# Four groups of value products at one place in a two-layer attention and mixture-of-experts kernel

## The chip, the cores and the metric

The kernel runs on one core of a Trainium2 chip. The metric is the device time of one execution in microseconds (us). The engines of the core are TensorE (PE), VectorE (DVE), ScalarE (ACT), GpSimd (POOL) and SyncE (SP, which issues most DMAs). Each has its own queue of instructions, worked off in order, and waits on semaphores for the others. PE writes its products into PSUM banks of 128 x 512 floats; the other engines read them from there and so free the bank.

## The reference

Four stages in a row, each `x = x + layernorm(stage(layernorm(x)))` on x of 4 x 512 x 256: an attention with rotated queries and keys, a mixture of 8 experts with capacity (top 2), a second attention without rotation, and a mixture of 8 experts and a shared one that is computed densely. The change touches the attentions alone. Their core, with 16 heads of 16 dimensions, is

```
scores = einsum('bshd,bthd->bhst', q, k) * scale
scores = where(tril, scores, -inf)
probs  = softmax(scores)
out    = einsum('bhst,bthd->bshd', probs, v)
return out @ wo + bo          # the first layer also adds the residual
```

## The kernel before

One program runs all stages on one core. `attention_phase` is called once for each attention layer (`rope` is true for the first). Its work goes in 16 steps: 4 batches of 4 groups of 4 heads. The loop over T runs 18 times and has 11 slots s in each turn. In turn T the queue of PE holds, interleaved slot by slot:

- the score units of step T (`max_unit`, L901): scores with the queries on the partitions, 4 heads in blocks of 128 queries, into one of 3 banks `ps_a` (matmul L913). DVE masks them and takes their row maxima (L1174).
- the probability units of step T-1 (`prob_unit`, L921): the scores a second time, with the keys on the partitions, into one of 2 banks `ps_b` (L932). Unit k stands at slot k + 3 (`prob_at`, `LAG`), the last two at slots 0 and 1 of the next turn. ACT takes the exponential into the SBUF tile `probs` (L858), which has 10 units of 128 x 512; POOL sets the masked part of the diagonal blocks to zero (L523). The row maxima are part of the product: PE transposes them (`less`, L943, the fill named "nm", at s = 1) into a bank of `ps_m`, ACT casts them into 8 rows of `q_st` (L727), and unit 0 needs that. In the second layer `q_st` is in two tiles, so there are two casts (`Q_TILES` is 2), and unit 2 needs the second one.
- the value products of step T-2 (`pv`, L947, matmul L953): probabilities times values, 4 heads side by side in strips of 32 columns, into the one bank `ps_pv`. Group j holds the products with keys of block j: 512, 384, 256 and 128 columns wide for j = 0 to 3. A group is four matmuls, and the profile counts two rows for each (8 for a group). Groups 0, 1 and 3 are issued by `values_of_old` (L1034): in the first layer together at s = 2, in the second at s = 1 with score unit 2 between group 0 and group 1. Group 2 follows at s = 5. ACT copies `ps_pv` to SBUF at s = 6 (L867).
- "fills" (`misc_plan`, L220): all else that PE does for the layer, each a short piece that goes into one of two banks `ps_m` in turn: transposes of the normalised input ("yt"), projections ("pr", "v"), transposes of the products ("otr", "ot"), the output ("out"), and in the first layer the routing of the experts ("rt", "lg", "rk"). The plan gives each a start and a "done" slot, at which ACT or DVE empties the bank: `early` starts at s = 3, `middle` at 6, `late` at 10, to be emptied at s = 1 of the next turn in the first layer and at s = 0 in the second. In the first layer DVE also rotates what a projection left (L1134).

With 2 banks a fill waits until the last but one fill's bank has been emptied. The number of score units ahead of DVE is bounded by 3 banks, that of probability units ahead of ACT by 2.

## Time and profile before

| what | us |
|---|---|
| median of 3 runs | 1017.89 |
| lowest, highest | 1015.88, 1021.38 |
| profiled execution | 1018.96 |
| its span in the profile | 1017.2 |

| engine | busy us | share of the span |
|---|---|---|
| DVE | 599.2 | 59% |
| ACT | 487.2 | 48% |
| POOL | 435.1 | 43% |

The profile is of one execution; its times count from the start of the span. Its page gives busy times by engine and by group of instructions; the trace behind it also answers what each engine did in a stretch (the timeline), what it waited for, and how busy the engines were and which TensorE clock was granted in a window. The first attention layer lies from about 31 to 260 us, the second from about 577 to 810 us. A row of a timeline joins neighbouring instructions of one line: start, time until the end of the last, engine, line, operation, result <- operands, count, and in brackets the idle time before it and what ended it. Matmuls are pipelined, so a row's time overlaps the next row; the cost of a row is read from its start to the next row's start.

### The profile page before, as it was taken

The numbers are of one execution on the slowest core, as the hardware profiler recorded it, in microseconds if no ns is written. First come the engines' busy times: TensorE is split into PE (matmuls) and PEld (weight loads), VectorE is DVE, ScalarE is ACT, GpSimd is POOL, SyncE is SP. The second block draws the span as 40 slices with busy tenths as digits, with TensorE's granted clock in tenths as the row PEclk, the third lists the DMA queues.
The fourth block names the chain that finished last, engine by engine and source line by source line (L and its number), as shares of the span: only waits on it lengthen the run. The fifth ranks groups of instructions, "written<-read, shape, count | busy, mean of one in ns | idle before, by whom it ended". The sixth has DMA issues, their size and how long they took to land. (4 is left out here: it accounts for less than half of the span.)

```text
span 1017.2 us, 17058 instructions
## 1 busy us (share of the span) xinstructions
PE 932.5 (92%) x5692; PEld 730.7 (72%) x5692; DVE 599.2 (59%) x1939; ACT 487.2 (48%) x874; POOL 435.1 (43%) x411
## 2 busy tenths in 40 slices
PE   7899999988789999999992899999999779999997
PEld 5566767665589999999992556565666458888886
DVE  5677787877524444444443787786686235453535
ACT  6356666555204444333445165766666444343432
POOL 5453443425733223323335554555353544634333
PEclk9899999888889999999996999999999789999999
DMA  5443122201232332333104672533421010202111
GB/s 195 148 166 140 63 93 75 73 16 42 79 138 89 118 134 104 123 134 132 43 36 135 201 243 89 178 108 124 151 63 32 1 53 1 95 22 94 62 54 42
DMA packets 51965, 98.90 MB, mean 97 GB/s; under 512 B 7579, under 2 KB 23835, under 8 KB 51766
## 3 DMA queue, kind: packets, MB, share of 16 engines
q1 hardware_dynamic: 48822, 89.62, 25.7%
q0 software_dynamic: 3072, 8.39, 2.6%
q8 instruction: 37, 0.61, 0.2%
q14 instruction: 34, 0.28, 0.1%
HBM read 61.63 MB, written 36.36 MB: 96 GB/s over the span
## 5 line engine op out<-in xcount | busy, mean ns | idle before, releaser
L858 ACT ACTIVATE a_probs<-a_ps_b 128x512 f32<-128x512 f32 x320 | 187.3, 602 | 113.1 <-PE a_ps_b L932 109.8
L1174 DVE CUSTOM_DVE_ANT_0 a_masked_s<-a_ps_a,a_mask_f 128x512 f32<-128x512 f32 (+1 forms) x256 | 153.3, 620 | 77.4 <-PE a_ps_a L913 73.3
L913 PE MATMUL a_ps_a<-a_k_st,a_q_st 96*128 96x384 f32 (+2 forms) x368 | 180.2, 501 | 7.5 <-DVE a_nmax L1174 4.0
L932 PE MATMUL a_ps_b<-a_q_st,a_k_st 104*128 104x384 f32 (+3 forms) x512 | 142.6, 343 | 10.9 <-ACT a_q_st L727 8.0
L523 POOL TENSOR_SCALAR_AFFINE_SELECT a_probs<-a_probs 128x512 f32<-128x512 f32 x128 | 80.8, 646 | 156.4 <-ACT a_probs L858 156.2
L932 PEld LDWEIGHTS a_ps_b<-a_q_st,a_k_st 104*128 104x128 f32 x512 | 98.8, 200 | 43.4 <-ACT a_probs L858 19.8
L1917 PE MATMUL exp_ps_o<-w_both,exp_h_hi 128*128 128x512 f32 x320 | 116.0, 403 | 0.0
L913 PEld LDWEIGHTS a_ps_a<-a_k_st,a_q_st 96*128 96x128 f32 x368 | 70.8, 197 | 55.1 <-DVE a_nmax L1174 29.1
L1835 ACT ACTIVATE exp_h_hi<-exp_ps_u 128x320 fp32r<-128x320 f32 x128 | 54.3, 439 | 86.8 <-PE exp_ps_u L1900 86.8
L953 PE MATMUL a_ps_pv<-a_probs,a_v 128*32 128x512 f32 (+3 forms) x1024 | 94.1, 481 | 1.9 <-POOL a_probs L523 1.9
L2065 POOL TENSOR_TENSOR dense_h_lo<-dense_mixed,dense_h_hi 128x512 fp32r<-128x512 f32 x40 | 53.1, 1328 | 96.9 <-ACT dense_h_hi L2130 96.9
L1874 DVE SCALAR_TENSOR_TENSOR exp_h_lo<-exp_ps_u,exp_h_hi 128x320 fp32r<-128x320 f32 x128 | 61.4, 490 | 55.2 <-ACT exp_h_hi L1835 54.3
L1919 PE MATMUL exp_ps_o<-w_both,exp_h_lo 128*128 128x256 f32 x320 | 89.7, 280 | 0.0
L1809 POOL TENSOR_TENSOR w_both<-w_raw,w_both 128x2048 fp32r<-128x2048 f32 x8 | 37.1, 4643 | 105.3 <-ACT w_both L1826 105.3
L1900 PE MATMUL exp_ps_u<-exp_x_t_hi,w_hi 128*128 128x320 f32 x256 | 79.5, 311 | 0.0
L1900 PE MATMUL exp_ps_u<-exp_x_t_lo,w_hi 128*128 128x320 f32 x256 | 79.3, 310 | 0.0
L1900 PE MATMUL exp_ps_u<-exp_x_t_hi,w_lo 128*128 128x320 f32 x256 | 79.3, 310 | 0.0
L1917 PEld LDWEIGHTS exp_ps_o<-w_both,exp_h_hi 128*128 128x128 f32 x320 | 60.1, 188 | 13.2
L2360 DVE TENSOR_TENSOR dense_product<-dense_gated,dense_ps_u 128x512 f32<-128x512 f32 x40 | 27.5, 688 | 68.9 <-PE dense_ps_u L2150 61.5
L2130 ACT CAST dense_h_hi<-dense_mixed 128x512 fp32r<-128x512 f32 x40 | 24.8, 620 | 81.6 <-DVE dense_mixed L2379 51.6
L1809 POOL TENSOR_TENSOR w_lo<-w_raw,w_hi 128x2048 fp32r<-128x2048 f32 x8 | 36.8, 4602 | 60.7 <-ACT w_hi L1826 60.7
L953 PEld LDWEIGHTS a_ps_pv<-a_probs,a_v 128*32 128x32 f32 x1024 | 27.1, 116 | 48.5 <-issue 37.4
(284 smaller groups left out, 2042.6 us busy)
## 6 DMA issues: line engine op xcount, KB each, us to landing
w_raw<-in_m_w SPq DMA_DIRECT2D x16, 1024.0 KB, 5.5
scratch<-a_hi SPq DMA_DIRECT2D x24, 512.0 KB, 3.2
dense_mix_rows<-mix_rows SPq DMA_DIRECT2D x9, 768.0 KB, 6.4
scratch<-a_lo SPq DMA_DIRECT2D x24, 256.0 KB, 3.0
a_q_st<-scratch SPq DMA_DIRECT2D x64, 96.0 KB, 2.3
a_k_st<-scratch SPq DMA_DIRECT2D x64, 96.0 KB, 2.3
exp_rows<-dispatched SPq DMA_DIRECT2D x9, 640.0 KB, 4.0
dispatched<-kept_sub SPq DMA_DIRECT2D x9, 512.0 KB, 2.9
```

The costliest lines, as they stand in the source:

```text
L523: nc.gpsimd.affine_select(out=blocks, in_=blocks, compare_op=ALU.is_ge, fill=0.0, base=0, pattern=[[0, HPG], [1, P]], channel_multiplier=- ...
L858: nc.scalar.activation(probs[:, k, :], ps_b[k % B_BANKS][:, :], ACT.Exp, scale=scale).then_inc(exps, 1)
L913: last = nc.tensor.matmul(ps[:, at:at + together * wd], q_st[t % STACKS][0:LEAD, h // PER_TILE, i * P:wd], k_st[t % STACKS][0:LEAD, h:h + ...
L932: last = nc.tensor.matmul(ps[:, at:at + wd], k_st[t % STACKS][0:TAIL, h, j * P:(j + 1) * P], q_st[t % STACKS][0:TAIL, h // PER_TILE, j * P ...
L953: last = nc.tensor.matmul(ps_pv[h * VW:(h + 1) * VW, at:SEQ], v[:, b % 2, j, g * HPG + h, :], rhs, start=(j == 0), stop=(j == 2), skip_gro ...
L1174: nc.vector.tensor_tensor_reduce(masked_s[n % 2][:, 0:wd], ps[:, 0:wd], mask_f[:, SEQ - wd:SEQ], -1.0, -NEG, ALU.add, ALU.min, nmax[:, t % ...
L1809: nc.gpsimd.tensor_tensor(of["lo"][:, :, :], of["raw"][:, :, :], of["hi"][:, :, :].bitcast(F32), ALU.subtract).then_inc(ready, 1)
L1835: nc.scalar.activation(h[0][:, f, half * HALF:(half + 1) * HALF], ps_u[n % U_BANKS][:, 0:HALF], ACT.Relu).then_inc(u_hi, 1)
L1874: nc.vector.scalar_tensor_tensor(h[1][:, f, cols], ps_u[n % U_BANKS][:, 0:HALF], 0.0, h[0][:, f, cols].bitcast(F32), ALU.max, ALU.subtract ...
L1900: last = nc.tensor.matmul(ps_u[(2 * f + half) % U_BANKS][:, 0:HALF], (w1["hi"], w1["lo"])[i][:, c, f * P:(f + 1) * P], x_t[j][:, c * CAP + ...
L1917: nc.tensor.matmul(bank[:, :], h[0][:, f, rows_at], w2["both"][:, f, :, :].rearrange("p k d -> p (k d)"), start=(f == 0), stop=False, skip ...
L1919: last = nc.tensor.matmul(bank[:, 0:D], h[1][:, f, rows_at], w2["hi"][:, f, :], start=False, stop=(f == FC - 1), skip_group_check=True)
```

## The change

All four groups of value products of a step are issued at one place, at s = 5, and are counted once instead of three times. (In turn 17, behind the last units, groups 0, 1 and 3 stand at s = 2 as before.) Score unit 2 of the second layer goes back to slot 2. So that ACT need not wait for value products that now come later, `probs` gets three units more: units 0 to 2 lie in two sets that alternate from step to step (`place`). The transposes of the maxima start at s = 2 in place of 1, the early fills at s = 2 in place of 3, and so ahead of probability unit 0. In the second layer the second cast of the maxima stands behind the first exponential. In the first layer 46 transposes of the identity into `ps_pv`, whose results nobody reads, are added at 13 places (`TURNS`). Three tiles of the routing lie in the place of the rotation's tables, which makes room for the three units.

```
+FRONT = 3
...
+def place(t, k):
+
+    if k == FRONT:
+        return k
+    return k + FRONT if k > FRONT else k + t % 2 * (FRONT + 1)
...
     def early(name, T):
-        put(name, T, 3, T, 5)
+        put(name, T, 2, T, 4)
...
-        put(("nm", t, 0), t + 1, 1, t + 1, 2)
+        put(("nm", t, 0), t + 1, 2, t + 1, 3)
...
-        probs = sb("probs", [P, PROBS, SEQ])
+        probs = sb("probs", [P, PROBS + FRONT, SEQ])
...
                 pool.wait_ge(exps, t * PROBS + (4, 8, 8, 10)[n])
-                blocks = (probs[:, 0:4, 0:P], probs[:, 4:8, 0:P], probs[:, 4:8, 3 * P:SEQ],
-                          probs[:, 8:10, :].rearrange("p k (h n) -> p (k h) n", h=2)[:, :, 0:P])[n]
+                first, middle, two = min(place(t, 0), FRONT), place(t, 4), place(t, 8)
+                blocks = (probs[:, first:first + HPG, 0:P], probs[:, middle:middle + HPG, 0:P],
...
-                    if Q_TILES == 2 and s == LAG and prob_at(T, s):
+                    if Q_TILES == 2 and s == LAG + 1 and prob_at(T, s):
                         less_evac(T - 1, 1)
...
                         act.wait_ge(b_full, t * PROBS + k + 1)
-                        if k in (0, 4, 8):
-                            need(act, pv_done, (t - 1) * 3 + (k // 4 + 1))
-                        nc.scalar.activation(probs[:, k, :], ps_b[k % B_BANKS][:, :], ACT.Exp,
+                        if k < FRONT:
+                            need(act, pv_done, t - 1)
+                        elif k == FRONT:
+                            need(act, pv_done, t)
+                        nc.scalar.activation(probs[:, place(t, k), :], ps_b[k % B_BANKS][:, :], ACT.Exp,
                                              scale=scale).then_inc(exps, 1)
...
                     if s == 6 and 0 <= T - 2 < STEPS:
-                        act.wait_ge(pv_done, (T - 2) * 3 + 3)
+                        act.wait_ge(pv_done, T - 1)
...
                 pe.wait_ge(masked, t * 4 + 1)
                 need(pe, pv_copied, t)
-                pv(t, 0).then_inc(pv_done, 1)
-                if not rope and t + 2 < STEPS:
-                    max_unit(t + 2, 2)
+                pv(t, 0)
                 pe.wait_ge(masked, t * 4 + 3)
                 pv(t, 1)
-                pv(t, 3).then_inc(pv_done, 1)
+                pv(t, 3)
...
+            TURNS = {(12, 8): 3, (12, 9): 3, (12, 10): 3, (13, 0): 3, (13, 8): 3, (13, 9): 3, (15, 9): 4, (15, 10): 4, (16, 0): 4,
+              (16, 8): 4, (16, 9): 4, (16, 10): 4, (17, 0): 4}
...
-                        if rope or s != 2:
-                            max_unit(T, s)
-                        elif T == 0:
+                        max_unit(T, s)
+                        if not rope and (T, s) == (0, 2):
                             turn_identity(nc, ps_b[1], ident, 12)
                     if prob_at(T, s):
                         prob_unit(*prob_at(T, s))
-                    if not rope and s == 1:
-                        if 0 <= T - 2 < STEPS:
-                            values_of_old(T - 2)
-                        elif T < STEPS:
-                            max_unit(T, 2)
                     for name, half in FILLS_AT.get((T, s), ()):
                         fill(name, half)
-                    if rope and s == 2 and 0 <= T - 2 < STEPS:
+                    if rope and (T, s) in TURNS:
+                        pe.wait_ge(pv_copied, T - 1 if s > 6 else T - 2)
+                        turn_identity(nc, ps_pv, ident, TURNS[T, s])
+                    if 0 <= T - 2 < STEPS and s == (2 if T == STEPS + 1 else 5):
                         values_of_old(T - 2)
-                    if s == 5 and 0 <= T - 2 < STEPS:
+                    if 0 <= T - 2 < STEPS and s == 5:
                         pe.wait_ge(masked, (T - 2) * 4 + 4)
                         pv(T - 2, 2).then_inc(pv_done, 1)
```

Below are three places as the two programs list them: line, operation, result <- operands, size, how often in a row. The lines of the changed kernel are counted in its own file: its L929 is the score unit's matmul, L948 the probability unit's, L959 the transposes of the maxima, L970 the value products, L1026 the fill of input transposes (L1009 before).

PE, second layer, turn 12, slots 1 to 5, before:

```order
L953 MATMUL a_ps_pv<-a_probs,a_v 32x512 x4
L913 MATMUL a_ps_a<-a_k_st,a_q_st 128x512
L953 MATMUL a_ps_pv<-a_probs,a_v 32x384 x4
L953 MATMUL a_ps_pv<-a_probs,a_v 32x128 x4
L943 MATMUL a_ps_m<-a_identr,a_nm 104x128 x4
L913 MATMUL a_ps_a<-a_k_st,a_q_st 128x512
L932 MATMUL a_ps_b<-a_q_st,a_k_st 128x512
L913 MATMUL a_ps_a<-a_k_st,a_q_st 128x384
L932 MATMUL a_ps_b<-a_q_st,a_k_st 128x512
L913 MATMUL a_ps_a<-a_k_st,a_q_st 128x384
L932 MATMUL a_ps_b<-a_q_st,a_k_st 128x512
L953 MATMUL a_ps_pv<-a_probs,a_v 32x256 x4
```

and in the changed kernel, slots 2 to 5:

```order
L929 MATMUL a_ps_a<-a_k_st,a_q_st 128x512
L959 MATMUL a_ps_m<-a_identr,a_nm 104x128 x4
L929 MATMUL a_ps_a<-a_k_st,a_q_st 128x512
L948 MATMUL a_ps_b<-a_q_st,a_k_st 128x512
L929 MATMUL a_ps_a<-a_k_st,a_q_st 128x384
L948 MATMUL a_ps_b<-a_q_st,a_k_st 128x512
L929 MATMUL a_ps_a<-a_k_st,a_q_st 128x384
L948 MATMUL a_ps_b<-a_q_st,a_k_st 128x512
L970 MATMUL a_ps_pv<-a_probs,a_v 32x512 x4
L970 MATMUL a_ps_pv<-a_probs,a_v 32x384 x4
L970 MATMUL a_ps_pv<-a_probs,a_v 32x128 x4
L970 MATMUL a_ps_pv<-a_probs,a_v 32x256 x4
```

Groups 0, 1 and 3 (32x512, 32x384 and 32x128) leave their place ahead of the transposes of the maxima (104x128) and stand with group 2 (32x256) behind probability unit 2. Score unit 2, which stood between the value groups, is the first row of the second list.

PE, first layer, turn 10, from the transposes of the maxima to the units behind them, before:

```order
L943 MATMUL a_ps_m<-a_identr,a_nm 104x128 x4
L913 MATMUL a_ps_a<-a_k_st,a_q_st 128x512
L953 MATMUL a_ps_pv<-a_probs,a_v 32x512 x4
L953 MATMUL a_ps_pv<-a_probs,a_v 32x384 x4
L953 MATMUL a_ps_pv<-a_probs,a_v 32x128 x4
L913 MATMUL a_ps_a<-a_k_st,a_q_st 128x512
L932 MATMUL a_ps_b<-a_q_st,a_k_st 128x512
L1009 MATMUL a_ps_m<-kept_ident,kept_sub 128x128 x4
```

and in the changed kernel:

```order
L929 MATMUL a_ps_a<-a_k_st,a_q_st 128x512
L959 MATMUL a_ps_m<-a_identr,a_nm 104x128 x4
L1026 MATMUL a_ps_m<-kept_ident,kept_sub 128x128 x4
L929 MATMUL a_ps_a<-a_k_st,a_q_st 128x512
L948 MATMUL a_ps_b<-a_q_st,a_k_st 128x512
L929 MATMUL a_ps_a<-a_k_st,a_q_st 128x384
L948 MATMUL a_ps_b<-a_q_st,a_k_st 128x512
L929 MATMUL a_ps_a<-a_k_st,a_q_st 128x384
L948 MATMUL a_ps_b<-a_q_st,a_k_st 128x512
```

Between the transposes of the maxima and probability unit 0 there stood a score unit and three value groups; now an early fill (four transposes of the input) and a score unit stand there. The value groups follow further down, behind unit 2.

ACT, second layer, turn 12, the casts of the maxima (L727, in the changed kernel L741) among the exponentials (L858, now L874), before:

```order
L721 COPY a_v<-a_ps_m 128x32x16
L858 ACTIVATE a_probs<-a_ps_b 128x512
L727 CAST a_q_st<-a_ps_m 8x512 x2
L858 ACTIVATE a_probs<-a_ps_b 128x512 x4
L867 COPY a_pv_sb<-a_ps_pv 128x512
```

and in the changed kernel:

```order
L874 ACTIVATE a_probs<-a_ps_b 128x512
L741 CAST a_q_st<-a_ps_m 8x512
L874 ACTIVATE a_probs<-a_ps_b 128x512
L741 CAST a_q_st<-a_ps_m 8x512
L874 ACTIVATE a_probs<-a_ps_b 128x512 x3
L883 COPY a_pv_sb<-a_ps_pv 128x512
```

The two casts stood together ahead of the first exponential; now the second one stands behind it. The copy of the products still follows the fourth exponential.

## Rows read from the trace of the kernel before

**Rows 1.** The page, first section: busy us, share of the span, instructions.

```profile
PE 932.5 (92%) x5692; PEld 730.7 (72%) x5692; DVE 599.2 (59%) x1939; ACT 487.2 (48%) x874; POOL 435.1 (43%) x411
```

**Rows 2.** PE's waits: engine, line, waited for: us in total, times, longest.

```profile
PE a_ps_b L932 <- ACT a_q_st L727: 8.0, 17, 0.8
...
PE a_ps_m L943 <- DVE a_nm L1197: 4.4, 5, 1.7
...
PE a_ps_pv L953 <- POOL a_probs L523: 1.9, 1, 1.9
```

**Rows 3.** Timeline of PE, first layer, turn 12: start us, us, instruction.

```profile
180.61 1.93 PE L953 MATMUL a_ps_pv<-a_probs,a_v 128*32 128x512 f32 x24
182.47 0.50 PE L913 MATMUL a_ps_a<-a_k_st,a_q_st 96*128 96x512 f32 x1
182.80 0.40 PE L932 MATMUL a_ps_b<-a_q_st,a_k_st 104*128 104x512 f32 x1
183.04 0.60 PE L1009 MATMUL a_ps_m<-kept_ident,kept_x 128*128 128x128 f32 x4
183.39 0.42 PE L913 MATMUL a_ps_a<-a_k_st,a_q_st 96*128 96x384 f32 x1
```

**Rows 4.** Timeline of PE, second layer, turn 12.

```profile
740.07 1.08 PE L1027 MATMUL a_ps_m<-a_w_v,a_y_t 128*128 128x256 f32 x4
740.80 0.59 PE L913 MATMUL a_ps_a<-a_k_st,a_q_st 96*128 96x512 f32 x1
...
742.90 1.06 PE L953 MATMUL a_ps_pv<-a_probs,a_v 128*32 128x512 f32 x8
743.89 0.50 PE L913 MATMUL a_ps_a<-a_k_st,a_q_st 96*128 96x512 f32 x1
744.32 1.07 PE L953 MATMUL a_ps_pv<-a_probs,a_v 128*32 128x384 f32 x16
745.32 0.58 PE L943 MATMUL a_ps_m<-a_identr,a_nm 128*104 128x128 f32 x4
745.74 0.45 PE L913 MATMUL a_ps_a<-a_k_st,a_q_st 96*128 96x512 f32 x1
746.67 0.47 PE L932 MATMUL a_ps_b<-a_q_st,a_k_st 104*128 104x512 f32 x1 [0.47 <-ACT a_q_st L727]
...
747.82 0.50 PE L932 MATMUL a_ps_b<-a_q_st,a_k_st 104*128 104x512 f32 x1
```

**Rows 5.** Timeline of ACT, the same place of the second layer.

```profile
745.94 1.06 ACT L727 CAST a_q_st<-a_ps_m 8x512 fp32r<-8x512 f32 x2 [2.32 <-PE a_ps_m L943]
747.17 1.78 ACT L858 ACTIVATE a_probs<-a_ps_b 128x512 f32<-128x512 f32 x3 [0.17 <-PE a_ps_b L932]
```

**Rows 6.** Groups of ACT's instructions, shapes apart: busy us, mean ns | idle before.

```profile
L887 ACT CAST w_up_hi<-a_wide_raw 128x640 fp32r<-128x640 f32 x4 | 2.9, 730 | 0.0
```

**Rows 7.** Timeline of DVE, first layer, turn 10: the rotation.

```profile
154.31 0.75 DVE L1134 SCALAR_TENSOR_TENSOR a_part_k<-a_ps_m,early_bias,early_rot 128x512 f32<-128x512 f32 x1
```

**Rows 8.** Timeline of PE, first layer, the same place of turn 10.

```profile
154.16 1.93 PE L953 MATMUL a_ps_pv<-a_probs,a_v 128*32 128x512 f32 x24
```

**Rows 9.** Windows: length, busy PE, PEld, DVE, ACT, POOL; clock, DMA share, GB/s.

```profile
192.00:198.90 6.90, 6.39 (x35) 3.63 (x36) 2.96 (x9) 0.58 (x1) 0.33 (x1) 0.51 0.21 56
235.80:260.70 24.90, 19.99 (x126) 12.29 (x125) 18.97 (x96) 9.96 (x18) 15.66 (x18) 0.73 0.14 48
284.20:298.10 13.90, 13.90 (x128) 13.70 (x126) 1.18 (x8) 0.00 (x0) 7.25 (x8) 1.00 0.34 122
605.00:608.40 3.40, 2.29 (x11) 1.27 (x10) 3.19 (x13) 2.25 (x4) 0.96 (x1) 1.00 0.79 267
608.40:615.20 6.80, 6.80 (x29) 5.09 (x28) 6.80 (x22) 3.37 (x6) 4.08 (x4) 0.50 0.15 56
```

**Rows 10.** Timeline of PE, first layer, turn 13.

```profile
192.50 0.92 PE L943 MATMUL a_ps_m<-a_identr,a_nm 128*104 128x128 f32 x4 [1.18 <-DVE a_nm L1197]
...
194.54 3.64 PE L953 MATMUL a_ps_pv<-a_probs,a_v 128*32 128x512 f32 x24
```

More of the change, by code:

```diff
@@ L369, in attention_phase @@
             ry_t = sb("ry_t", [P, KC, SEQ])
-            logits, ex_in, expd = sb("logits", [P, TILES, E0]), sb("ex_in", [P, TILES, E0 + 2]), sb("expd", [P, TILES, E0 + 2])
-            top, top_at, top_atf = sb("top", [P, TILES, 8]), sb("top_at", [P, TILES, 8], U32), sb("top_atf", [P, TILES, 2])
+            routed = rot[0][:, :].rearrange("p (t e) -> p t e", e=E0)
+            logits, top = routed[:, 0:TILES, :], routed[:, TILES:2 * TILES, :]
+            hot = routed[:, 2 * TILES:4 * TILES, :].rearrange("p (k t) e -> p k t e", k=2)
+            ex_in, expd = sb("ex_in", [P, TILES, E0 + 2]), sb("expd", [P, TILES, E0 + 2])
+            top_at, top_atf = sb("top_at", [P, TILES, 8], U32), sb("top_atf", [P, TILES, 2])
             total, inv_total = sb("total", [P, TILES]), sb("inv_total", [P, TILES])
             numbers = sb("numbers", [P, E0])
-            hot, hot_sum = sb("hot", [P, 2, TILES, E0]), sb("hot_sum", [P, TILES, E0], BF16)
+            hot_sum = sb("hot_sum", [P, TILES, E0], BF16)
             prior = sb("prior", [P, TILES + 1, E0], BF16)
             before, ones = sb("before", [P, P], BF16), sb("ones", [P, P], BF16)
-            picked, rank, fits = sb("picked", [P, 2, TILES, E0]), sb("rank", [P, 2, TILES]), sb("fits", [P, 2, TILES])
+            picked = rot[1][:, 0:2 * TILES * E0].rearrange("p (k t e) -> p k t e", k=2, e=E0)
+            rank, fits = sb("rank", [P, 2, TILES]), sb("fits", [P, 2, TILES])
             slot, far, put_at = sb("slot", [P, 2, TILES]), sb("far", [P, 2, TILES]), sb("put_at", [P, 2, TILES], U32)
@@ L520, in causal @@
                 pool.wait_ge(exps, t * PROBS + (4, 8, 8, 10)[n])
-                blocks = (probs[:, 0:4, 0:P], probs[:, 4:8, 0:P], probs[:, 4:8, 3 * P:SEQ],
-                          probs[:, 8:10, :].rearrange("p k (h n) -> p (k h) n", h=2)[:, :, 0:P])[n]
+                first, middle, two = min(place(t, 0), FRONT), place(t, 4), place(t, 8)
+                blocks = (probs[:, first:first + HPG, 0:P], probs[:, middle:middle + HPG, 0:P],
+                          probs[:, middle:middle + HPG, 3 * P:SEQ],
+                          probs[:, two:two + 2, :].rearrange("p k (h n) -> p (k h) n", h=2)[:, :, 0:P])[n]
                 nc.gpsimd.affine_select(out=blocks, in_=blocks, compare_op=ALU.is_ge, fill=0.0, base=0,
@@ L950, in pv @@
                     at = j * P
-                    rhs = {0: probs[:, h, :], 1: probs[:, 4 + h, 0:3 * P], 3: probs[:, 4 + h, 3 * P:SEQ],
-                           2: probs[:, 8 + h // 2, (h % 2) * 2 * P:(h % 2) * 2 * P + 2 * P]}[j]
+                    rhs = {0: probs[:, place(t, h), :], 1: probs[:, place(t, 4 + h), 0:3 * P],
+                           3: probs[:, place(t, 4 + h), 3 * P:SEQ],
+                           2: probs[:, place(t, 8 + h // 2), (h % 2) * 2 * P:(h % 2) * 2 * P + 2 * P]}[j]
                     last = nc.tensor.matmul(ps_pv[h * VW:(h + 1) * VW, at:SEQ], v[:, b % 2, j, g * HPG + h, :], rhs,
```

## The prediction

> **What bounds the kernel now.** The page's first section comes first: TensorE (PE) is busy 92% of the span [rows 1], so time is won by taking work or waits out of PE's queue. The view of PE's waits comes next. Of the waits inside the two attention layers the largest is that of a probability unit for ScalarE's (ACT's) cast of the row maxima, 8.0 us in 17 waits; PE's transposes of the maxima wait 4.4 us for VectorE (DVE), and one block of value products waits 1.9 us for GpSimd's (POOL's) mask [rows 2]. Then PE's timeline of turn 12 of each layer. In the first layer the reader is to see 24 value matmuls as one row, from 180.61 to the next row's start at 182.47 [rows 3]; in the second the same 24 as two rows with a score unit between them, and behind them the transposes of the maxima at 745.32, a score unit at 745.74 and a probability unit that starts at 746.67 after an idle 0.47 [rows 4].
>
> A measurement of this kernel can tell about 0.5% from no change: below 1012.8 us it is faster, above 1023.0 slower, by the median of 1017.89. The sum is made against the profiled execution, 1018.96, which is 1.07 above that median.
>
> **Fewer visits to the value products.** From start to start, 24 matmuls take 1.86 in one visit (182.47 - 180.61) [rows 3], and 0.99 + 1.00 in two (743.89 - 742.90, 745.32 - 744.32); the score unit between the two takes 0.43 (744.32 - 743.89) [rows 4] where the one behind a single visit takes 0.33 (182.80 - 182.47). So a visit more costs 0.13 + 0.10 = 0.23. The first layer goes from two visits to one in 15 steps, the second from three to one in 14 and from two to one in one: 15 + 29 = 44 visits, **-10.1**. Bounds: 44 x 0.13 = 5.7 and 44 x 0.30 = 13.2, were a pass back into the scores dearer by as much again.
>
> **The second layer's first units.** The wait of 0.6 (0.93 from 745.74 to 746.67 against 0.33 for a score unit alone) is there already in all 16 steps, and the chain behind it (transposes, cast, unit) stays. The second cast now stands behind the first exponential: two casts take 1.06, so one 0.53 [rows 5]. From unit 0 to unit 2 PE takes 1.15 today (747.82 - 746.67) [rows 4], set by ACT's exponentials of 1.78/3 = 0.59 [rows 5], and a cast between two of them goes on top: **+0.52**. By what is filled in at that place: four steps with nothing, +0.52 each, 2.1; turn 13 also finds a wide copy of 0.73 on ACT [rows 6], 0.6. Five with transposes (0.35 of PE, 183.39 - 183.04 [rows 3]): these leave the stretch between units 0 and 2, where most of them lay in the pause, for the pause ahead of unit 0, so about +0.35 each, 1.8. Three with projections, the same with a copy or a bank in the way, +0.3 each, 0.9. Three with output products: one part of 0.73 (740.80 - 740.07) [rows 4] leaves the stretch for a pause of 0.6, -0.7 each, -2.1. Together **+3.3**; bounds -6.5 (all fills cover, the cast hides in the slack of ACT) and +6 (0.4 for each of 15 steps).
>
> **The first layer's first units.** Today the value block of 1.86 lies between transposes and unit 0 and covers the cast. It goes behind unit 2, so the second layer's wait comes here: four steps with no fill at 0.93 - 0.33 = 0.6, +2.4. In the others a fill now stands ahead of unit 0, and it needs the bank that a late fill has just left. In turn 10 DVE starts the rotation that empties that bank at 154.31 and ends it at 155.06 [rows 7]; PE has come to this place at 154.16 and today does 1.86 of value products there [rows 8]. Without them it waits 0.9, and everything behind waits with it, the score units that feed DVE too. Five steps with transposes at 0.85: 4.2. Six with projections or outputs, between nothing and 0.9, taken at 0.5: 3.2. Together **+9.8**; bounds +4 (the fills cover the wait and DVE comes in time) and +14 (0.9 for all 15). The late fills stay at their slots, so I take the value nearer to the rows of turn 10.
>
> **Waits that should go.** The transposes of the maxima move one score unit later, and the value block, in which DVE and ACT catch up, now stands five score units ahead of them and not nine: **-4.4** (bounds 0 and -4.4) [rows 2]. The block that waits for POOL stands in the second layer's last turn but one, and now four slots later: **-1.9** (bounds 0 and -1.9).
>
> **The clock and the added transposes.** In 192.0 to 198.9 the granted clock is 0.51 [rows 9], the lower level (1.2 GHz); the 24 value matmuls take 3.64 there [rows 10] and 1.93 at the higher one (2.4 GHz) [rows 3]. They would give back 1.71, and the other 2.75 of PE's busy 6.39, taken at 0.4, another 1.1: 2.8 for the stretch, at most half of 6.39, 3.2. There is a second one like it at 209.1. It begins behind a wait of PE of 1.18 for the maxima [rows 10], and this wait should go: **-5.6** (bounds 0 and -6.4) if the clock then holds. Of the 46 identity transposes that the change puts around these places 26 stand in turns 12, 13 and 15, beside busy neighbours. 128 transposes took 13.90 [rows 9], 0.109 each: 26 x 0.109 = **+2.8**. The other 20 fall in the first layer's last two turns, where PE is busy 19.99 of 24.90 [rows 9], and are taken to lie in its pauses; if not, 5.0 in all, and if all lie in pauses nothing.
>
> That transposes count for the clock is read from the kernel's own: 284.2 to 298.1 holds 128 of them and little else on PE, at a granted clock of 1.00. The Trainium skill, "TensorE: Matmul & The Clock Gate", Part 4, says the opposite: the gate does not engage for transposes on TensorE, because these don't count as PE-busy in the same way. By the rule the term of -5.6 would be nothing. The trace speaks against it here, though not for a handful of transposes between other work.
>
> **The rest.** No queue is passed by anything on SP, and POOL's and SP's orders are the same. POOL's masks wait for the same exponentials; the wider probability buffer only moves where they lie. The routed tiles in the tables' place add no instruction. ACT's wait for the value products, now one per step, asks at unit 3 (slot 6) for the products of the step before, and these now stand at slot 5; units 0 to 2 have the other set of buffers, which was emptied a whole step earlier. Nothing waits there unless ACT is late, and then PE waits for ACT anyway.
>
> **Sum.** -10.1 + 3.3 + 9.8 - 4.4 - 1.9 - 5.6 + 2.8 = -6.1: 1018.96 - 6.1 = **1012.9 us**. Its own range is 1006 to 1017.5: the visits and the first units move it most. It sits on the bound of what can be told, so about half of its chance counts as faster and half as no change.
>
> **Rivals.**
>
> First, the chains are shorter than today's rows say (faster). Behind a value block of some 2.3 us DVE and ACT have nothing left over, the fills ahead of unit 0 cover its wait and the late banks come free in time. Then the second layer gives -2 in place of +3.3, the first +4 in place of +9.8: 11.1 less, **1001.8 us**. For it speaks that the fills are of the size of the wait (0.35 to 0.73 against 0.6); against it stands turn 10, where the bank and not the cast is late.
>
> Second, the clock falls as before (no change). The pause ahead of unit 0 is new in the first layer, and a few transposes may not make up for it: the term of 5.6 is lost, **1018.5 us**. The skill's rule above would make it come out this way. For it speaks that the fall at 192 followed a single wait of 1.18; against it the row of 128 transposes at full clock.
>
> Third, new falls of the clock (slower). In the second layer PE is busy 2.29 of 3.40 in 605.0 to 608.4, and behind it the granted clock is 0.50 for 6.8 us [rows 9]: such a stretch was enough. The change puts 0.6 to 0.9 of waiting into 15 steps of the first layer that had none there, and 0.5 more into most of the second's. Each fall costs 2.8 to 3.4 (half of 6.8), and from four falls more than today the kernel is slower: 1012.9 + 4 x 2.8 = **1024.1 us** or more. Against it: the second layer's turns have a wait of 0.47 today [rows 4], and most of them stay at full clock.
>
> That the change does not do what it says is no rival: the listed orders show the four groups in one row of PE's queue, and the fills ahead of the unit.
>
> **Chances.** The forecast 0.45, the first rival 0.22, the second 0.13, the third 0.14, mixtures and other things 0.06. Faster by over 0.5%: 0.24 of the forecast, the first rival's 0.22 and 0.02 of the rest, 0.48. Within 0.5%: 0.21 + 0.13 + 0.03 = 0.37. Slower: 0.14 + 0.01 = 0.15. The range reaches from 999, somewhat under the first rival with dearer visits, to 1025, the beginning of the third; what lies outside is the far part of both, under 0.2.
>
> **What would show it.** Right: the value products as one row of 32 of about 2.3 in both layers; the wait for ACT's cast in the list of PE's waits in both layers, with some 30 entries in place of 17; transposes and projections of the first layer waiting for DVE's rotation or ACT's copy at their new place; no wait for the maxima on PE; a granted clock of 1.00 from 192 to 216, less the shift. Wrong: value rows that are no shorter in sum than before; fills that start at once ahead of unit 0 (the first rival); half clock in turns 13 and 14 beside the added transposes (the second); more stretches of half clock than before behind the new waits (the third).

## The result, and the profile after

The changed kernel takes 1040.32 us (median of 10 runs, 1038.31 to 1042.37), the kernel before 1019.80 on the same chips (10 runs): ratio 1.0204, interval 1.0184 to 1.0224. It is 2% slower where 0.6% faster was forecast, and outside the range of 999 to 1025.

The profiled execution has a span of 1038.5 us, 21.3 more than before. The page's first line answers to [rows 1]:

```profile
PE 935.3 (90%) x5738; PEld 739.8 (71%) x5738; DVE 595.9 (57%) x1939; ACT 488.6 (47%) x874; POOL 435.7 (42%) x411
```

PE is busy 2.8 us longer in a span that is 21.3 longer: most of the time went into waits. Where it lies, by layer, in windows (length, busy us of PE, PEld, DVE, ACT and POOL with counts, granted clock, DMA share, GB/s). Before:

```profile
30.80:260.70 229.90, 218.82 (x1362) 146.64 (x1363) 178.82 (x671) 130.35 (x246) 99.30 (x116) 0.93 0.27 89
577.10:810.00 232.90, 214.40 (x1311) 137.82 (x1309) 166.96 (x601) 141.44 (x260) 117.42 (x135) 0.95 0.36 117
```

and after:

```profile
30.60:268.40 237.80, 218.42 (x1407) 152.32 (x1408) 175.01 (x667) 130.47 (x246) 98.94 (x116) 0.94 0.26 85
586.90:832.80 245.90, 217.65 (x1312) 140.15 (x1310) 166.78 (x601) 142.91 (x260) 117.69 (x135) 0.92 0.34 111
```

The first layer is 7.9 us longer, the second 12.9 (232.9 to 245.8 by the rows' own starts); what lies between them 2.1 longer and what follows 1.4 shorter. In the second layer the granted clock went from 0.95 to 0.92: 0.03 of 245.9 us is at most some 7 us. In the first it went from 0.93 to 0.94, at most 2 to 3 us won.

PE's waits answer to [rows 2]; here they are taken by layer. The first layer after the change:

```profile
PE a_ps_m L1034 <- DVE a_part_q L1148: 2.8, 3, 1.2
PE a_ps_m L1044 <- DVE kept_sub L1232: 2.6, 3, 1.1
PE a_ps_b L948 <- ACT a_q_st L741: 2.6, 7, 0.8
PE a_ps_m L1026 <- DVE a_part_k L1148: 1.9, 2, 0.9
PE a_ps_m L1026 <- ACT a_v L735: 1.8, 3, 0.6
PE a_ps_m L959 <- DVE a_nm L1211: 1.6, 2, 1.1
```

All but the last are new there, or nearly (the cast: 0.2 before): four rows of fills that wait 9.1 us for DVE or ACT to empty their bank, and 2.6 for the cast. The wait for the maxima, all of whose 4.4 us in [rows 2] lie in this layer, is down to 1.6. The second layer, before:

```profile
PE a_ps_b L932 <- ACT a_q_st L727: 7.8, 16, 0.8
PE a_ps_a L913 <- DVE a_nmax L1174: 4.0, 8, 1.5
```

and after:

```profile
PE a_ps_b L948 <- ACT a_q_st L741: 10.3, 16, 1.4
PE a_ps_a L929 <- DVE a_nmax L1188: 4.7, 8, 1.6
PE a_ps_m L959 <- DVE a_nm L1211: 3.7, 5, 1.7
PE a_ps_a L929 <- DVE a_nmax L1199: 2.6, 5, 0.8
```

The cast's wait grew from 7.8 to 10.3. The transposes of the maxima wait 3.7 us for DVE where they never waited, and the score units 4.7 + 2.6 where it was 4.0. POOL's mask is gone from the list, with its 1.9.

The second layer's turn 12, as in [rows 4], on PE:

```profile
760.88 0.40 PE L929 MATMUL a_ps_a<-a_k_st,a_q_st 96*128 96x512 f32 x1
761.12 0.50 PE L959 MATMUL a_ps_m<-a_identr,a_nm 128*104 128x128 f32 x4
761.51 0.50 PE L929 MATMUL a_ps_a<-a_k_st,a_q_st 96*128 96x512 f32 x1
762.43 0.47 PE L948 MATMUL a_ps_b<-a_q_st,a_k_st 104*128 104x512 f32 x1 [0.41 <-ACT a_q_st L741]
...
763.15 0.33 PE L929 MATMUL a_ps_a<-a_k_st,a_q_st 96*128 96x384 f32 x1
764.28 0.47 PE L948 MATMUL a_ps_b<-a_q_st,a_k_st 104*128 104x512 f32 x1 [0.80 <-ACT a_q_st L741]
764.69 4.05 PE L970 MATMUL a_ps_pv<-a_probs,a_v 128*32 128x512 f32 x32
768.67 0.44 PE L929 MATMUL a_ps_a<-a_k_st,a_q_st 96*128 96x384 f32 x1
```

and on ACT, as in [rows 5]:

```profile
761.71 0.58 ACT L741 CAST a_q_st<-a_ps_m 8x512 fp32r<-8x512 f32 x1
762.94 0.60 ACT L874 ACTIVATE a_probs<-a_ps_b 128x512 f32<-128x512 f32 x1 [0.66 <-PE a_ps_b L948]
763.56 0.58 ACT L741 CAST a_q_st<-a_ps_m 8x512 fp32r<-8x512 f32 x1
764.16 1.23 ACT L874 ACTIVATE a_probs<-a_ps_b 128x512 f32<-128x512 f32 x2
```

Unit 0 waits as before (0.92 from 761.51 to 762.43). Unit 2 now waits 0.80 for the second cast, which ACT starts at 763.56, behind the first exponential; from unit 0 to unit 2 it is 1.85 where it was 1.15. And the value block of 32 behind it takes 3.98, to 768.67, where it takes 2.29 in turn 8 (712.74 - 710.45): the clock fell in it, right behind the two waits. Turn 8 of the changed kernel:

```profile
710.45 2.36 PE L970 MATMUL a_ps_pv<-a_probs,a_v 128*32 128x512 f32 x32
712.74 0.44 PE L929 MATMUL a_ps_a<-a_k_st,a_q_st 96*128 96x384 f32 x1
```

The first layer's turn 10, as in [rows 8]:

```profile
159.80 0.39 PE L929 MATMUL a_ps_a<-a_k_st,a_q_st 96*128 96x512 f32 x1
160.03 0.50 PE L959 MATMUL a_ps_m<-a_identr,a_nm 128*104 128x128 f32 x4
161.47 0.66 PE L1026 MATMUL a_ps_m<-kept_ident,kept_sub 128*128 128x128 f32 x4 [0.95 <-DVE a_part_k L1148]
161.89 0.48 PE L929 MATMUL a_ps_a<-a_k_st,a_q_st 96*128 96x512 f32 x1
162.20 0.40 PE L948 MATMUL a_ps_b<-a_q_st,a_k_st 104*128 104x512 f32 x1
```

The early fill waits 0.95 at its new place for DVE's rotation, as worked out from [rows 7], and the score unit and unit 0 wait behind it.

### The profile page after: what moved, and what is told of

Same layout as the page of the kernel before. It is cut to its first block and busy times, and to the rows that moved or that the text cites. A ratio compares the mean times of both kernels' runs of the same rounds, so it can differ in the third digit from the quotient of the medians.

```text
span 1038.5 us, 17174 instructions
## 1 busy us (share of the span) xinstructions
PE 935.3 (90%) x5738; PEld 739.8 (71%) x5738; DVE 595.9 (57%) x1939; ACT 488.6 (47%) x874; POOL 435.7 (42%) x411
## 5 line engine op out<-in xcount | busy, mean ns | idle before, releaser
L874 ACT ACTIVATE a_probs<-a_ps_b 128x512 f32<-128x512 f32 x320 | 188.0, 603 | 161.4 <-PE a_ps_b L948 158.5
L929 PE MATMUL a_ps_a<-a_k_st,a_q_st 96*128 96x384 f32 (+2 forms) x368 | 177.7, 495 | 11.4 <-DVE a_nmax L1188 5.0
L948 PE MATMUL a_ps_b<-a_q_st,a_k_st 104*128 104x384 f32 (+3 forms) x512 | 143.5, 343 | 15.5 <-ACT a_q_st L741 12.9
L948 PEld LDWEIGHTS a_ps_b<-a_q_st,a_k_st 104*128 104x128 f32 x512 | 97.8, 197 | 52.5 <-ACT a_probs L874 26.6
L929 PEld LDWEIGHTS a_ps_a<-a_k_st,a_q_st 96*128 96x128 f32 x368 | 70.8, 196 | 46.8 <-issue 27.3
L970 PE MATMUL a_ps_pv<-a_probs,a_v 128*32 128x512 f32 (+3 forms) x1024 | 88.8, 494 | 0.0
L970 PEld LDWEIGHTS a_ps_pv<-a_probs,a_v 128*32 128x32 f32 x1024 | 31.6, 121 | 49.6 <-issue 47.9
```

The source lines that it names most:

```text
L874: nc.scalar.activation(probs[:, place(t, k), :], ps_b[k % B_BANKS][:, :], ACT.Exp, scale=scale).then_inc(exps, 1)
L929: last = nc.tensor.matmul(ps[:, at:at + together * wd], q_st[t % STACKS][0:LEAD, h // PER_TILE, i * P:wd], k_st[t % STACKS][0:LEAD, h:h + ...
L948: last = nc.tensor.matmul(ps[:, at:at + wd], k_st[t % STACKS][0:TAIL, h, j * P:(j + 1) * P], q_st[t % STACKS][0:TAIL, h // PER_TILE, j * P ...
L970: last = nc.tensor.matmul(ps_pv[h * VW:(h + 1) * VW, at:SEQ], v[:, b % 2, j, g * HPG + h, :], rhs, start=(j == 0), stop=(j == 2), skip_gro ...
```

## The experiments

The theory (A): the move of the value block uncovers the chain from the maxima over their transposes and casts to the probability units; the waits there, with the clock that falls behind some of them, are the loss. The rivals: the added transposes are the loss; it is the long block itself, wherever it stands. The ratios are to the kernel before, run beside each. The layers' lengths and clocks that are given are those of one profiled execution each, which can lie off the median of its kernel (1041.07 us in fills_behind, 1019.76 in before_cast_behind, 1022.08 in turns_layer_1).

**no_turns.** The changed kernel without `TURNS`:

```
-                    if rope and (T, s) in TURNS:
-                        pe.wait_ge(pv_copied, T - 1 if s > 6 else T - 2)
-                        turn_identity(nc, ps_pv, ident, TURNS[T, s])
```

> The changed kernel (1040.3 us) without the 46 added identity transposes. Theory A (the move of the value block uncovers the chain from the row maxima over their transposes and ACT's cast to probability unit 0, and the waits there, with the clock that falls behind some of them, are the loss): the transposes cost some 2 to 5 us of PE or win one stretch of the lower clock (2.8 to 3.4), so 1036 to 1043, still about 2% above the kernel before. Rival B (the added transposes are the loss): 1022 or less.

1037.61 us, ratio 1.0192 (1.0155 to 1.0229): 2.7 under the changed kernel in the medians, with intervals that overlap. The added transposes are not the loss.

**cast_ahead.** The second cast back ahead of the first exponential:

```
-                    if Q_TILES == 2 and s == LAG + 1 and prob_at(T, s):
+                    if Q_TILES == 2 and s == LAG and prob_at(T, s):
```

> The changed kernel with the second cast of the second layer back ahead of the first exponential. Theory A: unit 2 waits 0.7 us longer in the changed kernel (from unit 0 to unit 2 1.86 us in turn 12 against 1.15 before), so 15 turns give back 0.5 to 0.7 each, 7 to 10 us, and 1030 to 1033. Rival: the wait only moves from unit 2 to the units behind it, the chain ends with the last exponential anyway, 1039 to 1041.

1027.27 us, ratio 1.0095 (1.0058 to 1.0132): 13.0 less, more than was expected, and nearly two thirds of the whole loss. The second layer takes 232.2 in place of 245.8. The waits for the cast in this layer, and turn 12 on PE:

```profile
PE a_ps_b L948 <- ACT a_q_st L741: 2.0, 5, 0.8
```

```profile
756.97 0.47 PE L948 MATMUL a_ps_b<-a_q_st,a_k_st 104*128 104x512 f32 x1 [0.41 <-ACT a_q_st L741]
...
758.13 0.49 PE L948 MATMUL a_ps_b<-a_q_st,a_k_st 104*128 104x512 f32 x1
```

Unit 2 follows unit 0 by 1.16 again (758.13 - 756.97), and 8.3 us of waits are gone; the clock, 0.94 in the second layer where it was 0.92, can be the rest of the 13.0. In this layer 2.0 us are left (10.3 in the changed kernel, 7.8 in the one before), so the fills do cover unit 0's wait in most turns, and the 8.3 was unit 2's. The layer as a window:

```profile
587.30:819.50 232.20, 211.38 (x1313) 138.73 (x1311) 166.41 (x600) 140.35 (x260) 117.41 (x135) 0.94 0.35 117
```

What the visits win is seen in turns 7 to 11 of this layer, which run at full clock in every one of these profiles. Before, changed and cast_ahead:

```profile
670.75:740.80 70.05, 67.45 (x436) 45.86 (x434) 49.26 (x186) 44.74 (x83) 30.97 (x37) 1.00 0.37 121
```

```profile
689.61:758.87 69.26, 65.48 (x435) 46.61 (x434) 48.57 (x186) 44.98 (x83) 31.04 (x37) 1.00 0.37 122
```

```profile
686.19:753.41 67.22, 64.94 (x436) 46.62 (x434) 48.97 (x186) 44.30 (x83) 31.00 (x37) 1.00 0.38 126
```

Without the second cast between the exponentials the five turns are 2.8 us shorter than before; with it 0.8.

**fills_behind.** The early fills back behind unit 0:

```
     def early(name, T):
-        put(name, T, 2, T, 4)
+        put(name, T, 3, T, 5)
```

> The changed kernel with the early fills back at slot 3, behind probability unit 0 (the transposes of the maxima stay at slot 2). Theory A in its first-layer part: the fills ahead of unit 0 wait 0.7 to 1.1 us for a bank that DVE or ACT has not emptied (11 turns), behind unit 0 that wait is covered by the wait for the cast, so the first layer loses 4 to 8 us less; in the second layer, where the bank is free in time, the cover is lost and it gains nothing or loses 2 to 4: in all 1034 to 1041. Rival: the fills cover the cast's wait in both layers, and without them it gets 4 to 8 slower, 1044 to 1048.

1035.64 us, ratio 1.0167 (1.0128 to 1.0205), 4.7 less. Its profile is of an execution that is 5.4 slower than its median; there the first layer is 4.4 shorter than in the changed kernel (233.4), the second 3.5 longer (249.3). The first layer's fills wait for a bank at slot 2; in the second they cover part of the cast's wait there, which is 12.0 us without them and 10.3 with them. The first layer's waits for the cast are now

```profile
PE a_ps_b L948 <- ACT a_q_st L741: 10.1, 16, 1.4
```

in place of 2.6, and the 9.1 of the fills are not in its list any more. By these rows that is 1.6 won; the layer's half-clock stretches differ as well, and one profile doesn't settle the rest of the 4.4. In turn 10 it is 1.32 from the transposes of the maxima to unit 0 (159.70 to 161.02), with the fill behind it, where the changed kernel took 2.17 (162.20 - 160.03) with the fill ahead of it.

**values_at_2.** All four groups at one place, but at slot 2, with the transposes of the maxima, the early fills and the second cast back at their old places. The added transposes, the wider `probs` and the moved tiles of the routing stay:

```
-        put(name, T, 2, T, 4)
+        put(name, T, 3, T, 5)
...
-        put(("nm", t, 0), t + 1, 2, t + 1, 3)
+        put(("nm", t, 0), t + 1, 1, t + 1, 2)
...
-                    if Q_TILES == 2 and s == LAG + 1 and prob_at(T, s):
+                    if Q_TILES == 2 and s == LAG and prob_at(T, s):
...
-                    if 0 <= T - 2 < STEPS and s == (2 if T == STEPS + 1 else 5):
+                    if 0 <= T - 2 < STEPS and s == 2:
...
-                    if 0 <= T - 2 < STEPS and s == 5:
+                    if 0 <= T - 2 < STEPS and s == (5 if T == STEPS + 1 else 2):
```

> The four value groups at one place, but at slot 2, between the transposes of the maxima (slot 1) and unit 0, the early fills behind unit 0 and the second cast ahead of the first exponential. Theory A: the block covers the cast in both layers, the visits saved remain, so 1005 to 1016, under the kernel before. Rival C (it is the long block itself, in which ACT and DVE starve, that costs, wherever it stands, or the mask of the last units comes too late for it): 1025 or more.

1017.65 us, ratio 0.9989 (0.9968 to 1.0010): the loss is gone, and with it the rival of the long block; nor can the wider `probs` and the moved tiles alone make it, as they are in this version. But the gain of theory A did not come, which gave 1005 to 1016. The waits of PE in the second layer tell where it went:

```profile
PE a_ps_m L959 <- DVE a_nm L1211: 7.1, 6, 1.8
PE a_ps_a L929 <- DVE a_nmax L1188: 4.2, 8, 1.5
PE a_ps_pv L970 <- POOL a_probs L537: 2.7, 1, 2.7
```

Of the wait for the cast 0.2 us is left there, where it was 7.8. But PE now waits 7.1 for the maxima, for which it never waited in this layer before, and 2.7 for a mask (1.9). The value block used to stand ahead of the transposes of the maxima and gave DVE the time to finish them; behind them it covers the cast, and DVE is late. That is so in turns 2, 3, 6, 13, 14 and 16, where all of the 7.1 lies. In turns 7 to 11 there is no such wait, and the five turns take 65.32 where they took 70.05:

```profile
680.72:746.04 65.32, 64.83 (x436) 47.15 (x434) 47.93 (x180) 43.96 (x82) 30.41 (x37) 0.99 0.39 130
```

So the gain is there in some turns and is lost in others.

**mixed.** No added transposes, the first layer of values_at_2, the second of cast_ahead (slots 1, 3 and 2 for transposes of the maxima, early fills and values in the first layer, 2, 2 and 5 in the second).

> No added transposes; the first layer as in values_at_2 (transposes of the maxima at slot 1, the four value groups at slot 2, early fills at 3), the second as in cast_ahead (transposes at slot 2, early fills at 2, values at 5, second cast ahead of the first exponential). Theory A, with the layers' own times: the first layer 228.5 us or 2 to 3 less without the transposes, the second 232.2, against 229.9 and 232.9 before, so 1013 to 1018. Rival (the added transposes hold the clock in the first layer, and without them more stretches fall to half): 1019 to 1024.

1018.63 us, ratio 1.0007 (0.9991 to 1.0023): just above the upper end of what was expected from the two layers' times. It doesn't tell the two cases apart.

**before_cast_behind.** One part of the change alone, in the kernel before:

```
-                    if Q_TILES == 2 and s == LAG and prob_at(T, s):
+                    if Q_TILES == 2 and s == LAG + 1 and prob_at(T, s):
```

> The kernel before with one part of the change alone: the second cast of the second layer behind the first exponential. Theory A: the cast is in the chain of units 0 to 2 wherever the values stand, 0.5 to 0.7 in 15 turns and the clock that falls behind some of the longer waits: 7 to 13 us slower, 1026 to 1032. Rival (it costs only because the long value block follows right behind unit 2): 1018 to 1022.

1024.12 us, ratio 1.0077 (1.0051 to 1.0103): 7.2 slower than the kernel before beside it (1016.96; the expected numbers were counted from 1019). So the cast costs without the long value block behind it, with 13.9 us of waits for it:

```profile
PE a_ps_b L932 <- ACT a_q_st L727: 13.9, 26, 1.4
```

By turns of the second layer it does not cost the same everywhere. Turns 4, 8, 10 and 14, where a fill of four transposes stands between units 0 and 2, are 0.57 to 0.60 longer than before. Turns 5, 7, 9, 11 and 15, where that fill is a projection or an output product, differ by 0.03 at most, and PE's wait for the cast is the 0.47 to 0.48 of before: there the longer fill covers the second cast. Turns 12 and 13, with no fill there, are 3.3 and 3.1 longer, each with 6.8 us at half clock. Turns 1, 2 and 6 don't fit this (+0.6, -0.1, 0.0).

Its first layer is the same as before, instruction by instruction, and takes 222.8 us where the profile of before showed 229.9. Turns 13 and 14, by windows:

```profile
189.10:203.90 14.80, 12.12 (x94) 8.79 (x94) 12.97 (x63) 8.42 (x18) 4.84 (x6) 1.00 0.10 28
203.90:217.80 13.90, 12.45 (x96) 9.04 (x96) 11.14 (x52) 9.02 (x21) 2.49 (x4) 1.00 0.11 29
```

There is no fall of the clock here, and the two turns take 28.7 where they took 34.6 (189.2 to 223.8) with the stretches of [rows 9, 10]. The falls that the prediction counted on undoing belonged to that execution.

**before_turns.** The 46 transposes alone, in the kernel before (`TURNS` and its three lines put in).

> The kernel before with the 46 identity transposes alone. If they hold the granted clock in turns 13 and 14 of the first layer (6.8 us at half each): 2.8 to 5.6 won less 2.8 to 5 for the transposes, 1014 to 1020. If they only cost PE time: 1021 to 1025. The profile's low-clock stretches in turns 13 to 17 tell which.

1021.18 us, ratio 1.0041 (1.0024 to 1.0058): 4.2 slower. Turns 13 and 14 of the first layer run at full clock, but so they do in before_cast_behind without the transposes; turns 12 and 15 are 0.8 and 0.7 longer than there (12.22 against 11.46, 12.67 against 12.01). The transposes win nothing that the medians show, and the mean granted clock of the executions is 0.953 with and without them.

**turns_layer_1.** cast_ahead with transposes in the waits of four turns of the second layer:

```
+                    if not rope and T in (2, 3, 12, 13) and s in (1, 2, 3):
+                        pe.wait_ge(pv_copied, T - 2)
+                        turn_identity(nc, ps_pv, ident, 6)
```

> cast_ahead (1027.3 us) with 18 identity transposes, six at each of slots 1, 2 and 3, in turns 2, 3, 12 and 13 of the second layer, where PE waits and the clock falls. If transposes count for the clock: the half-clock stretches of turns 2, 3 and 13 (17 us together, worth 8) go or shrink, less 72 x 0.109 = 7.9 where they don't fall into waits: 1020 to 1027. If they don't count: the stretches stay and it is 1028 to 1036.

1027.42 us, ratio 1.0105 (1.0082 to 1.0128), against 1027.27 without them: no difference. By windows of turns 2 and 3, first cast_ahead, then with the transposes, where turn 6 is a third row:

```profile
611.10:628.50 17.40, 14.55 (x73) 7.70 (x71) 14.55 (x48) 7.87 (x15) 6.78 (x7) 0.80 0.38 129
628.50:645.10 16.60, 14.89 (x82) 9.60 (x81) 10.14 (x45) 8.27 (x16) 8.32 (x9) 0.79 0.28 88
```

```profile
606.60:622.00 15.40, 13.61 (x91) 8.51 (x89) 14.83 (x48) 8.29 (x16) 6.80 (x7) 1.00 0.42 146
622.00:636.50 14.50, 13.46 (x98) 10.25 (x99) 10.07 (x45) 7.76 (x15) 8.33 (x9) 1.00 0.33 101
662.80:680.60 17.80, 15.46 (x84) 8.89 (x83) 15.23 (x48) 9.78 (x20) 6.95 (x7) 0.81 0.37 129
```

At the same waits filled with transposes the granted clock stays at 1.00 where it was 0.80 and 0.79, and the two turns are 4.1 us shorter. Turn 2 of the second layer fell in part to half clock in all twelve other profiles of this study; this is the only one in which it did not. So the transposes held the clock in these turns, as far as one profile shows it; the mean clock of all six executions, 0.957 against 0.954 of cast_ahead's six, points the same way. The Trainium skill, "TensorE: Matmul & The Clock Gate", Part 4, has it that they don't count as PE-busy in the same way; by that these two turns would have fallen as in the others, and the rows of this profile disagree. The second layer as a whole is no shorter in this profile (turns 0 to 15 take 212.2 against 212.6 in cast_ahead): turn 12, where nothing had fallen, is 0.9 longer, and turn 6 fell, 3.1 longer. Turn 6 also fell in by_turn, which has none of these transposes, so that fall isn't shown to be theirs.

**three_undone.** The changed kernel without `TURNS`, with the second cast ahead and with the first layer's early fills behind unit 0; values at slot 5, transposes of the maxima at slot 2.

> The changed kernel with three of its parts undone at once: no added transposes, second cast ahead of the first exponential, early fills of the first layer behind unit 0 (those of the second stay ahead of it). If the parts add up: 1040.3 less 13.0, less 4.4 (the first layer's part of fills_behind), less 2.7: 1020, with the value block still at slot 5. If they overlap (one wait hidden behind the other): 1023 to 1028. What is left against 1017 is the cast's wait in the first layer's turns (0.6 each) less the saved visits.

1023.52 us, ratio 1.0058 (1.0034 to 1.0082). The interval takes in 1020 to 1025, so it doesn't tell adding from overlapping; that this version, with values still at slot 5, is slower than the kernel before is told.

**nm_at_1.** three_undone with the transposes of the maxima at slot 1:

```
-            put(("nm", t, 0), t + 1, 2, t + 1, 3)
+            put(("nm", t, 0), t + 1, 1, t + 1, 2)
```

> three_undone with the transposes of the maxima back at slot 1 in both layers, values at slot 5. If the chain from maxima to unit 0 sets the time, a score unit more covers the cast and it is 3 to 6 faster than three_undone. Rival (DVE's maxima are late at slot 1 without the pause of a value block ahead of them, as in values_at_2, where PE waited 10.7 us for them): the wait moves from the cast to the maxima, same or up to 5 slower.

1020.96 us, ratio 1.0045 (1.0020 to 1.0071), 2.6 less with intervals that overlap: open. The waits show both at work; the second layer's:

```profile
PE a_ps_m L959 <- DVE a_nm L1206: 8.6, 8, 1.8
```

It is 3.6 in three_undone. In the first layer the wait for the cast goes from 10.0 to 8.9 and that for the maxima from 2.2 to 3.5. What a slot more wins for the cast is lost at the maxima, as the rival had it; whether anything of the 2.6 is real, the intervals leave open.

**by_turn.** The place chosen by turn (no `TURNS`, second cast ahead, first layer with transposes of the maxima at slot 1 and early fills at 3, second at 2 and 2, in turn 1 at 3):

```
+def values_at(rope, T):
+
+    if T == STEPS + 1:
+        return 2
+    if rope:
+        return 2
+    return 1 if T in (2, 3, 13) else 5
...
+def last_group_at(rope, T):
+
+    if T == STEPS + 1:
+        return 5
+    if rope:
+        return 2 if T in (5, 7, 9, 11, 15) else 5
+    return values_at(rope, T)
...
-                    if 0 <= T - 2 < STEPS and s == (2 if T == STEPS + 1 else 5):
+                    if 0 <= T - 2 < STEPS and s == values_at(rope, T):
                         values_of_old(T - 2)
-                    if 0 <= T - 2 < STEPS and s == 5:
+                    if 0 <= T - 2 < STEPS and s == last_group_at(rope, T):
```

> A version after what the runs show: the first layer as before, but group 2 joined to the others in turns 5, 7, 9, 11 and 15 (fills behind them keep ACT and DVE covered; values_at_2 was 0.3 faster in these and 0.4 slower in others); the second layer as in cast_ahead, but in turns 2, 3 and 13, where it fell to half clock, the whole block at slot 1 ahead of the transposes of the maxima, and in turn 1 the early fill behind unit 0. Theory A: about -1.5 in the first layer and -6 to -9 in the second against before: 1007 to 1011. Rival (which turns fall to half clock is a matter of the execution and not of the order): 1014 to 1018.

1009.71 us, ratio 0.9922 (0.9894 to 0.9950): 0.8% faster than the kernel before, and within theory A's 1007 to 1011. Its layers:

```profile
30.40:254.10 223.70, 212.61 (x1361) 144.12 (x1362) 177.90 (x671) 129.71 (x246) 99.33 (x116) 0.95 0.27 91
573.20:802.20 229.00, 210.45 (x1312) 139.97 (x1310) 166.01 (x601) 140.51 (x260) 117.25 (x135) 0.94 0.36 119
```

The time came out as theory A had it; its parts did not. The second layer takes 229.0 against 232.9, 3.9 less and not 6 to 9, and the falls to half clock that the choice of places was to avoid came in two of the three turns (turn 2 for 6.8 us, turn 3 for 3.4); turn 6 fell for 6.8, which held before. The mean granted clock of the six executions is 0.955, that of the kernel before beside them 0.954, so against that kernel at most 1.5 of the 6.8 us are the clock's. (Against mixed, with 0.951, up to 5 of the 9 us can be.) The gain lies in the turns that hold their clock; turns 7 to 11 take 66.81 against 70.05:

```profile
670.41:737.22 66.81, 64.88 (x436) 46.61 (x434) 48.53 (x185) 44.32 (x83) 30.93 (x37) 1.00 0.38 127
```

The first layer takes 223.7. Against before_cast_behind, whose first layer is that of before without falls in turns 13 and 14, turns 5, 7 and 11 are 0.3 shorter each (13.59 against 13.90 or 13.91) and turn 15 0.25, turn 9 gains nothing, and turn 13 fell to half clock here. The rival, that the falls are a matter of the execution alone, gave 1014 to 1018; the number is refuted, its reason is not, as the gain came from elsewhere.

## Why the prediction was wrong

The step that failed most is that of the second layer's first units: the second cast was priced inside a term of +3.3 with no clock in it, and putting it back ahead of the exponential wins 13.0 of the 20.5 us (cast_ahead). Next come the maxima of the second layer, which the prediction left out, and the first layer's fills. Term by term:

**The visits** (forecast -10.1). Right in size where nothing else spoils it. In turns of the second layer that hold the clock, as turn 8, the four groups cost 2.29 in one row of 32, where turn 12 of before has 0.99 + 1.00 and 0.57 for group 2; the score unit that stood between two visits costs 0.24 (761.12 - 760.88) against 0.43: 0.46 for two visits, as priced. In turns 7 to 11 cast_ahead is 2.8 shorter than before, where 5 x 0.46 = 2.3 was priced. In the changed kernel the second cast takes most of that back in the same turns.

**The second layer's first units** (+3.3). The wait for the cast grew by 2.5 (10.3 - 7.8), near the 3.3, but by luck, as two errors cancel: unit 0's wait is covered better than forecast (7.8 to 2.0, as cast_ahead shows), and unit 2's is dearer, 8.3 in all. Turn 12 shows 0.70 (1.85 against 1.15) for the priced 0.52; beside cast_ahead the changed kernel takes 0.64 to 0.67 more in turns 4, 8, 10 and 14, whose fill is four transposes, priced at 0.35; 0.4 to 0.8 in turns 5 and 9 with projections, priced at 0.3; and 0.1 to 0.2 in turns 7, 11 and 15 with output products. In the kernel before, fills of the last two kinds between units 0 and 2 covered the cast (before_cast_behind); ahead of unit 0 the projections do not. And the term had no clock in it: undone, the cast gives back 13.0 us and not 8.3, and the mean granted clock of the executions goes from 0.948 to 0.954; alone in the kernel before it costs 7.2.

**The clock in the second layer** (the third rival, 0.14). It came: 0.92 for 0.95, at most some 7 us. Over all executions the mean granted clock is 0.948, against 0.952 to 0.954 in the three groups of the kernel before; by span x (1 - clock) that is 54 us against 47 to 49, so the clock accounts for at most 8 of the 20.5. The prediction saw the mechanism in turn 2 of before and gave it a small chance, on the ground that most turns hold their clock with one wait of 0.47. Turn 12 has two waits, and the clock falls in the block behind them. But such waits alone don't settle it: turn 6 has three, 2.3 us in all, and holds its clock. The rival also looked to the first layer more than to the second.

**The first layer's first units** (+9.8). Right in kind, 1.7 too small: the fills wait 9.1 and the cast 2.4 more, 11.5 in all. (The six steps at 0.5 are 3.0 and not 3.2, a slip of 0.2.) Turn 10 shows the wait of 0.95 where 0.9 was worked out.

**Waits that should go** (-4.4 and -1.9). The wait for POOL went. That for the maxima went in the first layer by 2.8 of 4.4. (The value block stood eight score units of the step ahead there, slots 3 to 10, and not nine.) What the step left out is the second layer: there the value block stood right ahead of the transposes of the maxima, and in that pause DVE finished them. With the block gone they wait 3.7, and the score units 3.3 more for DVE (4.7 + 2.6 - 4.0). The prediction said what a moved block covers behind it and did not ask, in this layer, what it covered ahead. values_at_2 shows the same pause taken away with the block at another place: 7.1.

**The clock in the first layer** (-5.6). The size of the two falls was right, 28.7 against 34.6 for the two turns, and the cause wrong; in the changed kernel's profile one of the two is gone. The falls in turns 13 and 14 come and go: turn 14 has one in eight of the thirteen profiles, the changed kernel's among them, and none in the other five, with and without added transposes. A stretch of one execution was booked as a property of the kernel.

**The added transposes** (+2.8). In keeping with the runs: 2.7 by no_turns, which is not clear of noise, and 4.2 (2.4 to 5.9) by before_turns.

By layers: for the first the terms give -3.45 + 9.8 - 4.4 - 5.6 + 2.8 = -0.9, measured +7.9; of the 8.8 between them 1.7 are the fills and the cast, 1.6 the maxima, 2 to 4 the clock. For the second they give -6.7 + 3.3 - 1.9 = -5.3, measured +12.9; of the 18 between them up to 7 are the clock and 7 the waits for DVE (3.7 + 3.3). The rest, 1.5 to 3.5 in the first layer and 4 or more in the second, is not settled. By turns, the second layer's loss lies in turns 1 to 3, 12 and 13, which are 14.5 longer than before; the other eleven are 1.9 shorter in sum. Of turns 1 to 15, those with no early fill are 2, 3, 12 and 13.

What stays open: why a turn falls to half clock in one execution and not in another of the same instructions. Against falls in turns 2 and 3 of the second layer filling the waits helped in the one profile there is, without a gain in the median; for the others only the count of profiles is known.

## What to carry to other kernels

A block of PE work that is moved away leaves two things open, what it covered behind it and the rest that it gave to the engines ahead of it; before saving a visit, look at which chain ends in that place (here the cast and the maxima), and choose the place turn by turn, as by_turn does. Price an instruction that is put between two links of a chain in full, unless a row shows what covers that very link: a projection between units 0 and 2 hid the second cast (before_cast_behind), and moved ahead of unit 0 it did not. And a stretch of lower clock in one execution is no term of a sum until a second profile of the same instructions shows it again.

## What the runs showed of the hardware

The same first layer ran in 229.9 and 222.8 us in two executions, for the most part by stretches at half clock that came in one and not in the other. Identity transposes put into PE's waits went with a granted clock of 1.00 in two turns that are at 0.79 and 0.80 without them, in one profile of each; they take 0.109 us each (128 in 13.90 us), and the kernel's median did not move (1027.42 against 1027.27). Three rows of value products in place of one cost 0.46 us more: 2.56 against 2.29 for the same matmuls, and 0.43 against 0.24 for the score unit between two of them.
